# New order of four engine queues between the state-space block and the routing

## The edit

The queues of four engines are ordered anew between the scan and the choice of tokens. ACT takes the two turned chunks first and the squares of chunk 2 ahead of the first ReLU; the output product of chunk 3 goes ahead of the first `proj` on TensorE; VectorE norms chunk 3 ahead of the second statistics of chunk 0 and takes the third statistics of chunk 1 behind all the second ones. The third norm of chunk 2 moves from ACT to VectorE. The turns of the chunks 2 and 3 stand side by side, and filling products stand ahead of them and ahead of the turn of chunk 0. The turned chunk 3 takes another PSUM bank, and `fc` of chunk 3 waits for the ReLU of chunk 1 by name.

```diff
--- before.py
+++ after.py
@@ -241,7 +241,7 @@
 
         def turned_bank(c):
 
-            return (5, 7, 5, 7)[c]
+            return (5, 7, 5, 3)[c]
 
         def fc_bank(c):
 
@@ -365,7 +365,7 @@
         s_states_first_half = sem("states_first_half")
         s_states_times_c_first_half = sem("states_times_c_first_half")
         s_states_times_c_on_pool = sem("states_times_c_on_pool")
-        s_ffn_in_last_chunk = sem("ffn_in_last_chunk")
+        s_ffn_in_on_vector = sem("ffn_in_on_vector")
         s_row_probs = sem("row_probs")
         s_ln1_shifts = sem("ln1_shifts")
         s_ln1 = sem("ln1")
@@ -467,7 +467,7 @@
                     load_c(k - RING + 1)
 
             for c in range(NC):
-                sp.wait_ge(*((s_ffn_in, c + 1) if c < NC - 1 else (s_ffn_in_last_chunk, 1)))
+                sp.wait_ge(*((s_ffn_in, c + 1) if c < HC else (s_ffn_in_on_vector, c - HC + 1)))
                 sp.dma_start(xb_dram.rearrange("(t p) d -> p t d", p=P)[:, c * CT:(c + 1) * CT, 0:DM],
                              xb[:, c, :, :]).then_inc(s_ffn_in_stored, 16)
             def load_expert(e):
@@ -605,19 +605,22 @@
                 pool.tensor_tensor(nb3[:, 1, c, :], nm[:, c, :], rs3[:, 1, c, :], ALU.mult).then_inc(s_ln3_scales, 1)
 
             rms_scales(2)
+            rms_scales(3)
             second_scales(0)
-            rms_scales(3)
             third_scales_and_shifts(0)
             second_scales(1)
-            third_scales_and_shifts(1)
             second_scales(2)
             second_scales(3)
-            third_scales_and_shifts(2)
-
-            pool.wait_ge(s_ln3_stats, NC)
-            pool.tensor_scalar(vv2[:, 3, :], mv2[:, 1, 3, :, 1], LN_EPS, None, ALU.add)
-            pool.drain()
-            pool.tensor_tensor(rs3[:, 1, 3, :], vv2[:, 3, :], expn[:, 0:CT], ALU.pow).then_inc(s_ln3_scales, 1)
+            third_scales_and_shifts(1)
+
+            def third_scales(c):
+                pool.wait_ge(s_ln3_stats, c + 1)
+                pool.tensor_scalar(vv2[:, c, :], mv2[:, 1, c, :, 1], LN_EPS, None, ALU.add)
+                pool.drain()
+                pool.tensor_tensor(rs3[:, 1, c, :], vv2[:, c, :], expn[:, 0:CT], ALU.pow).then_inc(s_ln3_scales, 1)
+
+            third_scales(2)
+            third_scales(3)
             pool.tensor_scalar(nm[:, :, :], mv2[:, 0, :, :, 0], -1.0, None, ALU.mult)
             pool.drain()
             pool.tensor_tensor(nb3[:, 0, :, :], nm[:, :, :], rs3[:, 0, :, :], ALU.mult).then_inc(s_ln2_shifts, 1)
@@ -867,16 +870,16 @@
 
 
             take_normed(0)
+            take_normed(1)
+            squares(2)
             relu(0)
             square_relu(0)
-            take_normed(1)
-            squares(2)
-            relu(1)
-            square_relu(1)
             squares(3)
             take_normed(2)
+            relu(1)
+            take_normed(3)
+            square_relu(1)
             relu(2)
-            take_normed(3)
             square_relu(2)
             relu(3)
             square_relu(3)
@@ -884,14 +887,13 @@
             take_ffn_in(0)
             third_norm(1)
             take_ffn_in(1)
-            third_norm(2)
             take_ffn_in(2)
             take_ffn_in(3)
 
             act.activation(warm[:, 2:3], zero[:, 0:1], ACT.Exp)
             act.wait_ge(s_logits_less_max, 1)
             act.activation(LG[:, :, :], LG[:, :, :], ACT.Exp).then_inc(s_exp_logits, 1)
-            act.wait_ge(s_ffn_in_last_chunk, 1)
+            act.wait_ge(s_ffn_in_on_vector, HC)
             act.wait_ge(s_ln2_shifts, 1)
             for t in range(NT):
                 c, j = divmod(t, CT)
@@ -1148,22 +1150,25 @@
             gate(2)
             gate(3)
             rms_normed(2)
+            rms_normed(3)
             second_stats(0)
             third_stats(0)
-            rms_normed(3)
             second_stats(1)
-            third_stats(1)
             second_stats(2)
             second_stats(3)
+            third_stats(1)
             third_stats(2)
             third_stats(3)
 
-            c = NC - 1
-            dve.wait_ge(s_ln3_scales, NC)
-            for j in range(CT):
-                last = dve.tensor_scalar(xb[:, c, j, :], XA[:, c * CT + j, :], mv2[:, 1, c, j, 0:1],
-                                         rs3[:, 1, c, j:j + 1], ALU.subtract, ALU.mult)
-            last.then_inc(s_ffn_in_last_chunk, 1)
+            def third_normed(c):
+                dve.wait_ge(s_ln3_scales, c + 1)
+                for j in range(CT):
+                    last = dve.tensor_scalar(xb[:, c, j, :], XA[:, c * CT + j, :], mv2[:, 1, c, j, 0:1],
+                                             rs3[:, 1, c, j:j + 1], ALU.subtract, ALU.mult)
+                last.then_inc(s_ffn_in_on_vector, 1)
+
+            third_normed(2)
+            third_normed(3)
             for c in range(NC):
                 dve.wait_ge(s_logit_product, c + 1)
                 dve.tensor_tensor(LG[:, :, c * CT:(c + 1) * CT].rearrange("p e t -> p t e"),
@@ -1501,6 +1506,8 @@
                     skip_term(3)
             def fc(c):
                 pe.wait_ge(s_hn_t, c + 1)
+                if c == NC - 1:
+                    pe.wait_ge(s_relu, HC)
                 for f in range(FH):
                     last = pe.matmul(PS[:, fc_bank(c) + f, :], fcw[:, f * P:(f + 1) * P], hnT[:, c, :],
                                      start=True, stop=True)
@@ -1515,7 +1522,7 @@
                 last.then_inc(s_proj_product, 1)
 
             def turn_ffn_in(c):
-                pe.wait_ge(*((s_ffn_in, c + 1) if c < NC - 1 else (s_ffn_in_last_chunk, 1)))
+                pe.wait_ge(*((s_ffn_in, c + 1) if c < HC else (s_ffn_in_on_vector, c - HC + 1)))
                 for j in range(CT):
                     last = pe.transpose(PS[:, x2_bank(c), j * P:(j + 1) * P], xb[:, c, j, :], ident[:, :])
                 last.then_inc(s_ffn_in_turned, 1)
@@ -1533,27 +1540,27 @@
             turn_normed(1)
             out_product(2)
             fc(0)
+            out_product(3)
+            proj(0)
+            turn_normed(2)
             fc(1)
-            proj(0)
-            out_product(3)
-            turn_normed(2)
+            turn_normed(3)
+            fc(2)
+            fc(3)
             proj(1)
-            fc(2)
-            turn_normed(3)
-            fc(3)
             proj(2)
             proj(3)
+            warm_up(4)
             turn_ffn_in(0)
             warm_up(4)
             logits(0)
             turn_ffn_in(1)
             warm_up(4)
             logits(1)
+            warm_up(8)
             turn_ffn_in(2)
-            warm_up(3)
+            turn_ffn_in(3)
             logits(2)
-            turn_ffn_in(3)
-            warm_up(2)
             logits(3)
             pe.wait_ge(s_constants, 2)
             warm_up(14, 3)
```

## The computation

```python
# first block, on the normed x
x = x + mamba(rmsnorm(x), ...)                  # its last step: y @ out_proj_w.T
h = rmsnorm(x)
h = square(relu(h @ c_fc_w.T))                  # 128 -> 256
x = x + h @ c_proj_w.T                          # 256 -> 128
# around it
x = x0 + layernorm(x)                           # second norm
# experts
xf = layernorm(x)                               # third norm
route_prob = softmax(xf @ Ws + bs).T            # logits, 8 experts
route_vals, routes = top_k(route_prob, 256)
# gather, gelu(xin @ W1 + b1) @ W2 + b2, scale, scatter-add, fourth norm, sum
```

## Where the time went without the edit

| measure | value |
|---|---|
| time, median of 3 runs | 417.17 us (416.77 to 418.29) |
| time of the profiled execution | 415.84 us, span 414.0 us |
| busy: PE, VectorE, ACT, GpSimd | 71%, 76%, 43%, 66% of the span |
| scan, end of its last VectorE step | 257.8 us from the span's start |
| last addition of logits on VectorE begins | 301.8 us |

### Profiler output for the unedited kernel

One profiled execution on the slowest core, in us unless ns is written; L12 is line 12 of the kernel. 1 busy time (PEld: TensorE's weight loads), 2 busy tenths in 40 slices (PEclk: granted clock), 3 DMA queues, 4 the chain that ended last, 5 costly groups with the idle time before them and its releaser, 6 DMA issues.

```text
span 414.0 us, 3667 instructions
## 1 busy us (share of the span) xinstructions
PE 293.5 (71%) x1106; PEld 151.4 (37%) x1106; DVE 315.5 (76%) x489; ACT 178.4 (43%) x292; POOL 274.3 (66%) x163
## 2 busy tenths in 40 slices
PE   7899815879676694977876688798686756998000
PEld 2334202323222232523332233476542333987000
DVE  4979999999999999999999998266367760222246
ACT  2578894444443333455433336447350041543003
POOL 4832696999999997399999994055300007788723
PEclk9999865999896977996989989999689996999655
DMA  7389243245554557235456210001550002573563
GB/s 189 99 219 327 83 159 101 102 120 184 203 204 138 184 185 230 74 101 172 154 183 199 104 51 0 1 2 30 149 135 0 0 0 51 140 152 33 77 165 101
DMA packets 33212, 49.69 MB, mean 120 GB/s; under 512 B 5574, under 2 KB 22700, under 8 KB 33196
## 3 DMA queue, kind: packets, MB, share of 16 engines
q1 hardware_dynamic: 29772, 45.24, 35.1%
q0 software_dynamic: 3424, 4.26, 5.8%
HBM read 43.92 MB, written 5.57 MB: 120 GB/s over the span
## 4 chain that ended last, share of the span: by engine, by line
DVE 30%; POOL 22%; issue 21%; PE 13%; ACT 6%; DMA 4%; POOLq 3%; DVEq 1%; SPq 0%; ACTq 0%
DVE PS L1080 9%; POOL DB L586 7%; POOL ffn_sum_rows L643 4%; POOL DB L561 4%; POOL DB L634 4%; DVE PS L1090 4%; DVE DB L1083 3%; PE PS L1463 3%; DVE DB L1088 2%; DMA ffn_sum_rows<-DB,idx 2%; PE PS L1400 2%; PE PS L1565 2%; DVE PS L1037 1%; PE PS L1444 1%; DMA X<-in_L_attn_x_dram 1%
## 5 line engine op out<-in xcount | busy, mean ns | idle before, releaser
L1463 PE MATMUL PS<-DB,ident 128*128 128x512 f32 x256 | 132.3, 671 | 50.0 <-POOL DB L561 36.3
L586 POOL TENSOR_TENSOR DB<-DU,BC 128x2048 f32<-128x2048 f32 x31 | 140.1, 4544 | 6.9 <-PE PS L1463 5.9
L1463 PEld LDWEIGHTS PS<-DB,ident 128*128 128x128 f32 x256 | 52.7, 214 | 128.5 <-issue 70.9
L1080 DVE TENSOR_TENSOR_SCAN PS<-PS,DB 128x1024 f32<-128x1024 f32 x32 | 73.0, 2281 | 1.1 <-POOL DB L586 0.8
L739 ACT ACTIVATE PS<-DT,aneg 128x1024 f32<-128x1024 f32 x32 | 35.8, 1118 | 68.4 <-DVE DB L1083 65.9
L748 ACT ACTIVATE PS<-DT,aneg 128x1024 f32<-128x1024 f32 x32 | 35.7, 1117 | 45.2 <-DVE DB L1092 25.8
L561 POOL TENSOR_TENSOR DB<-DB,BC 128x1024 f32<-128x1024 f32 x19 | 45.1, 2374 | 6.7 <-DVE DB L1088 6.7
L1088 DVE TENSOR_TENSOR_SCAN DB<-PS,DB 128x1024 f32<-128x1024 f32 x19 | 43.3, 2279 | 0.0
L634 POOL DMA_INDIRECT DB<-ffn_in_rows,idx x16 | 15.5, 971 | 41.0 <-DVE idx L1288 36.5
L1083 DVE TENSOR_TENSOR DB<-PS,BC 128x1024 f32<-128x1024 f32 x32 | 39.2, 1225 | 1.1
L1349 PE MATMUL PS<-ones_b 128*128 128x512 bf16 x113 | 32.8, 431 | 1.8 <-POOLq L511 1.8
(11 more groups left out here) (214 smaller groups left out, 443.3 us busy)
## 6 DMA issues: line engine op xcount, KB each, us to landing
BC<-bc_rows SPq DMA_DIRECT2D x64, 512.0 KB, 4.6
DA<-in_L_ffn_W_dram SPq DMA_DIRECT2D x16, 256.0 KB, 3.9
DB<-ffn_sum_rows SPq DMA_DIRECT2D x8, 256.0 KB, 4.3
ffn_sum_rows<-zero POOLq DMA_DIRECT2D x4, 384.0 KB, 4.8
X<-in_L_attn_x_dram SPq DMA_DIRECT2D x4, 256.0 KB, 4.3
ffn_in_rows<-DB SPq DMA_DIRECT2D x4, 256.0 KB, 2.4
out_dram<-DB SPq DMA_DIRECT2D x4, 256.0 KB, 2.5
XA<-in_L_attn_conv_w_dram SPq DMA_DIRECT2D x1, 512.0 KB, 4.8
```

The source lines that it names most:

```text
L586: pool.tensor_tensor(DB[:, i, :, :], DU[:, b, :, :], BC[:, i, 0, :].unsqueeze(1).broadcast_to([P, H, T]), ALU.mult).then_inc(s_input_term, 1)
L1080: dve.tensor_tensor_scan(states[0], states[0], DB[:, i, 0, :], 0.0, ALU.mult, ALU.add).then_inc(s_states_first_half, 1)
L1463: last = pe.matmul(PS[:, 2 * hc + h, :], ident[:, :], DB[:, i, h, hc * CH:(hc + 1) * CH], start=(k % NS == 0), stop=False, skip_group_chec ...
```

## A guess before measuring

No engine is full in the reordered stretch; each waits for another queue's order. Gaining 3.4 us up to the last norm and handing back 1 to 1.5 was summed to about 2.2 to 2.5 us: 414.8 us, range 412.0 to 417.5.

## Timing with the edit

The kernel now needs 1.1% less time.

The changed kernel takes 412.58 us (median of 7, 410.05 to 414.92) against 416.85 us (median of 7, 415.36 to 418.29). The ratio is 0.9892, 95% interval 0.9857 to 0.9928: 4.3 us faster, between 3.0 and 6.0 us. In a second batch the same kernel took 414.23 us against 417.43, ratio 0.9898 (0.9824 to 0.9973).

The account below looks back on a forecast made before the run.

Parts of the forecast that it names:

- The front half: Up to the last norm: earlier squares of chunk 2, fourth projection 5 us earlier, last normed chunk 3.4 us earlier.
- The place of the gap: TensorE between logits of chunk 0 and turn of chunk 1: some 3.8 us of gap, half clock expected again.
- The way from the last norm to the last addition of logits: Chunk normed near 291.8 us, fills end near 296.5, turns and logits 3.3 us, addition near 299.8 instead of 301.79.
- the 1 to 1.5 handed back: Eight fills on TensorE end near 296.5 us, later than the chunk they precede, and hand back 1 to 1.5 us.
- the later return of the clock: TensorE behind the gap: half clock until the eight fills end near 296.5 us, full clock for turns and logits.
- The feared case: Clock at half through fills, turns and logits: last addition near 302.5 us, kernel 417.9 us; no separate chance given.
- What follows only shifted: Behind the last addition of logits on VectorE: everything only shifts, with no further gain or loss counted.

## Afterwards

### Why the prediction was right on the direction and short on the size

The main cause of the outcome (412.58 us against 416.85, ratio 0.9892) is the new order of the queues up to the last norm. Distances here count from the gates, the VectorE products with which the tail begins. In every one of the six profiles with the new order the last chunk was normed 32.7 to 32.9 us behind the gates, and in both with the old order at 36.0, so 3.1 to 3.3 us are gained there. The way from there to the last addition of logits depends on the clock of TensorE: it was 1.4 us shorter than before in one profile of the changed kernel and 1.2 us longer in the other, so that the tail, up to that addition, is 4.6 or 2.1 us shorter. With the new order but the fills and turns of before, the kernel took 414.36 us, ratio 0.9896, though in its one profile, the longest of four executions, half clock took back part of this, and the tail was 1.7 us shorter than before.

1. The front half, right. The prediction had the squares of chunk 2 earlier, the last projection ending 21.9 us behind the gates and the last chunk normed 3.4 us earlier. Measured: 21.9 us and 3.24 us. The chain was made by adding durations of the old trace in the new order of each queue; that sufficed, as these instructions hardly changed their lengths.

2. The place of the gap, right. It said that TensorE would now idle some 3.8 us between the logits of chunk 0 and the turn of chunk 1, and come out at half clock. Measured: 4.3 us and 0.50 in both profiles. The turn of chunk 1 has to wait because VectorE takes the third statistics of this chunk behind all the second ones; ACT had waited 3.70 us for the scales that follow from them.

3. The way from the last norm to the last addition of logits, mis-sized. The prediction reckoned 8.0 us for it, 1.5 longer than the 6.5 before, since eight fills at half clock would end after the norm of the chunk that they precede, and forecast 2.2 to 2.5 us in all. Its own figures give a little less: 2.0 us by the positions (301.79 less 299.8), 1.9 to 2.4 by 3.4 less the 1 to 1.5 handed back. In one profile this way took 5.17 us: the clock was back in the logits of chunk 1, ahead of the fills, which took 1.89 us. In the other it took 7.72 us, the fills 3.57, nearly as forecast. The prediction gave one size to a term that took two: it reckoned with the later return of the clock alone. The medians, 4.3 us below before in the first batch and 3.2 in the second, lie between the two tails, 4.6 and 2.1 us shorter; as far as the profiles show, the forecast was short by this term. How often each occurs was not measured: there are two profiles of this kernel, and its eleven times, from 410.05 to 415.39 us, hold the spread of the rest of the kernel as well.

4. The feared case did not come. A clock that stays at half through the fills, the turns and the logits was to leave the kernel no faster. In both profiles of the changed kernel the logits of the last two chunks ran at full clock (1.95 us for both): where the eight fills ran at half, the clock came back behind them. In the one profile without these fills the clock did stay at half up to the last logits, 9.5 us long (3.58 us for the logits of two chunks), but then there were no fills to wait for, and the kernel took 411.16 us, ratio 0.9845. So the eight fills cost about as much as they bring.

5. What was not seen: the two halves of the change work against each other. The new fills and turns put into the old kernel alone gave a ratio of 0.9901, nearly the whole gain, for two reasons. There the eight fills lie in the pause that TensorE had ahead of the turn of chunk 2, and the clock stayed full through it; and the turns stand side by side without the five fills that had stood between turns and logits. The way from norm to addition fell from 6.54 to 2.84 us; an estimate from the profiles gives some 1.6 us of it to the clock and 2.0 to the rest. The new order moves that pause one chunk forward, ahead of the turn of chunk 1, and the fills then stand behind it. With sixteen fills in the pause and none behind it, the new order took 409.97 us, ratio 0.9811, with a tail of 35.80 us against 37.95 and 40.48: 6.8 us shorter than before, about the sum of the two halves. The norm of chunk 2 on VectorE had no part in the gain: with it back on ACT, chunks 2 and 3 were normed 4.1 us before their turns began, and the tail was 40.52 us, where the changed kernel with the same late return of the clock had 40.48.

6. What follows only shifted, as forecast: from the first product of the choice of tokens to the end of the span there were 107.8 us before, and 108.5 and 108.1 us in the two profiles of the changed kernel.

What stays open: which of the reordered queues the 3.1 to 3.3 us up to the last norm are owed to was not separated. The kernel before has one profile, and its tail of 42.56 us may not be the middle of its executions: that execution took 415.84 us, and six of the seven others took longer. What the clock did is read from one profile of each kernel, two of the changed one. And the times fell by more than the tail for the kernel without the eight fills (6.5 us by the medians, 3.8 us in the tail of its profile), whose gates also came 1.2 us earlier than in the profile before; that part is not explained by the change.

### What to carry to other kernels

When a reorder makes the work ahead of an engine shorter, look for where its pauses go: fills that are to hold a clock up must stand in the pause itself; a fill behind the pause delays the work that has come in the meantime, here by about as much as the clock behind it was worth. Sum the chain over the queues by the durations of the old trace, and price the clock behind each pause twice, for both levels, as two cases of the forecast. When two parts of a change gain about the same and the whole gains no more than either, one of them may have moved the wait that the other was made for; run each alone.

### What the runs showed of the hardware

The return of the clock is not a property of the kernel alone. With the same instructions behind the same idle time of 4.3 us, the granted clock was back ahead of the eight fills in one execution (they took 1.89 us) and only behind them in another (3.57 us). The Trainium skill, "TensorE: Matmul & The Clock Gate", Part 1, says that the number of slow products at the start of one and the same kernel differs from run to run. The two profiles show the like behind a pause within a kernel.

The moment of the fall differs too: at the same gap of 4.3 us the mean granted clock within it was 0.99 in one profile, 0.84 in the other, and TensorE came out of it at 0.50 each time.

A busy row is no sign of a full clock: without the eight fills TensorE is shown busy for 9.53 of 9.53 us with turns, fills and logits, at 0.50 throughout. And in the kernel with the fills in the gap the clock, full at the start, fell within the last logits, with TensorE shown busy for 5.87 of 6.60 us (0.90 in this stretch, 0.51 in the next); why it fell there is not shown.
